# The first products of eight experts in fp32 instead of three fp16 products, with weight splitting moved between engines

## The diff under test

1. `hidden`: one fp32 product per expert and half from `w1` and `feat` replaces the three fp16 products. So `w1` is no longer split (one 1024-column piece less for ScalarE and for GpSimd), and `xh` and `xl` of this normed input are not made (one ScalarE copy and one VectorE operation per half). `hidden/0` waits for `feat` and for the transfer of the weights.
2. Weight pieces that ScalarE splits are now also scaled by ScalarE (a second `copy` of 512 columns per piece); GpSimd only subtracts. VectorE's own pieces stay as they were.
3. The context keys' multiplication by `q_scale*k_scale` moves from GpSimd to VectorE, which reads them from PSUM; ScalarE's copy of them is gone, and GpSimd keeps the multiplication by the norm.
4. The query halves get a buffer of their own, as `w1` now stays in use.
5. The four lists are reordered, and the idle products go from 135 to 108. `own.lin1` now stands ahead of `other.ca`, `own.hidden/0` ahead of `other.lin2`.

```diff
 PE_ORDER = """
-    set.idle/26/0 set.fold_w set.fold_bias own.x_turn own.fold set.context_kv set.idle/11/2 set.query_keys
-    own.n1_turn set.idle/2/3 other.x_turn other.fold own.scores set.idle/11/3 other.n1_turn set.ctx_turn
-    set.value_out other.scores own.probs_turn own.ca set.idle/21/0 other.probs_turn own.n2_turn
-    set.ctx_rows1 other.ca own.lin1 own.lin2 set.idle/10/4 set.ctx_turn1 set.idle/8/4 other.n2_turn
-    other.lin1 own.y_turn own.gate0 other.lin2 set.idle/9/2 own.hidden/0 own.hidden/1 own.out/0 own.hidden/2
-    own.out/1 own.hidden/3 own.out/2 own.hidden/4 other.y_turn own.out/3 other.gate0 own.hidden/5
-    own.hidden/6 own.out/4 own.out/5 own.hidden/7 own.out/6 own.out/7 other.hidden/0 other.hidden/1
-    other.out/0 other.hidden/2 other.out/1 other.hidden/3 other.hidden/4 own.lat_turn other.out/2
-    other.out/3 other.hidden/5 own.q_rows own.k_rows other.out/4 other.out/5 own.v_rows other.hidden/6
-    other.hidden/7 own.k_turn/0 own.k_turn/1 own.q_turn/0 other.out/6 own.q_turn/1 other.out/7 late.attn/0
-    late.attn/1 late.attn/2 other.lat_turn late.attn/3 other.k_rows late.attn/4 late.attn/5 other.v_rows
-    late.attn/6 other.k_turn/0 other.k_turn/1 late.attn/7 late.attn/8 late.attn/9 late.attn/10 late.attn/11
-    late.attn/12 late.attn/13 late.attn/14 late.attn/15 late.attn/16 late.attn/17 late.attn/18 late.wo_first
-    late.wo set.idle/37/2 late.z_turn late.route late.gate_up/0 late.gate_up/1 late.gate_up/2 late.gate_up/3
-    late.shared late.gate_up/4 late.comb1_turn late.gate_up/5 late.weights/1 late.weights/2 late.gate_up/6
-    late.gate_up/7 late.weights/3 late.down/1 late.down/2 late.down/3 late.weights/4 late.weights/5
-    late.gate_up/8 late.gate_up/9 late.weights/6 late.weights/7 late.gate_up/10 late.gate_up/11
-    late.weights/8 late.weights/9 late.down/4 late.down/5 late.down/6 late.down/7 late.weights/10
-    late.weights/11 late.gate_up/12 late.gate_up/13 late.weights/12 late.weights/13 late.gate_up/14
-    late.gate_up/15 late.weights/14 late.gate_up/16 late.weights/15 late.down/8 late.down/9 late.down/10
-    late.down/11 late.down/12 late.down/13 late.down/14 late.weights/16 late.down/15 late.turn_back
-    late.down/16
+    set.idle/22/0 own.x_turn set.fold_w set.fold_bias set.context_kv set.idle/3/1 own.fold set.idle/11/2
+    set.query_keys own.n1_turn other.x_turn other.fold own.scores set.ctx_turn set.value_out other.n1_turn
+    set.idle/5/1 other.scores own.probs_turn own.ca set.idle/14/0 other.probs_turn own.n2_turn set.ctx_rows1
+    own.lin1 other.ca own.lin2 set.idle/18/4 other.n2_turn set.ctx_turn1 other.lin1 own.y_turn own.gate0
+    own.hidden/0 other.lin2 own.hidden/1 own.out/0 own.hidden/2 own.hidden/3 own.out/1 own.out/2
+    own.hidden/4 own.hidden/5 own.out/3 other.y_turn own.hidden/6 other.gate0 own.hidden/7 own.out/4
+    own.out/5 other.hidden/0 own.out/6 own.out/7 other.out/0 other.hidden/1 other.hidden/2 other.hidden/3
+    other.out/1 own.lat_turn other.hidden/4 other.out/2 other.out/3 own.q_rows own.k_rows other.hidden/5
...
-BY_VECTOR = 9
+BY_VECTOR = 8
...
+        q16_rows = sb("q16_rows", [P, NT * H1 * 2 * D1], F16)
...
@@ -587,6 +590,9 @@
                     last.then_inc(attn0_psum[h], 1)
                 elif name == "probs_turn":
                     pe.wait_ge(attn0_dve[h], PROBS_READY)
+                    if h == OTHER and ROWS_FIRST:
+                        pe.wait_ge(ssc_ready, 2)
+                        pe.wait_ge(vc_ready, 1)
                     pe.wait_ge(*((vp_ready, 1) if h == OTHER else (ctx_feat, 1)))
                     for g in range(2):
                         for t in range(NT):
@@ -628,12 +634,11 @@
                     last.then_inc(gate_psum[h], 1)
                 elif name == "hidden":
                     if k == 0:
-                        pe.wait_ge(split_ready[h], 1)
-                        pe.wait_ge(low_done, 1 + [p for p in SPLIT_ORDER if p < FIRST_G].index(0))
+                        pe.wait_ge(feat_ready[h], 4)
+                        pe.wait_ge(slab_in[IN_E], 16)
                     if k >= 2:
                         pe.wait_ge(relu_ready[h], k - 1)
-                    mm3(one(bank(h, EXPERT[k % 2])), [W16("w1", s, k) for s in range(2)],
-                        [xh[:, h, :], xl[:, h, :]]).then_inc(h_psum[h], 1)
+                    mm(one(bank(h, EXPERT[k % 2])), W("w1", k), feat[:, h, :], start=True, stop=True).then_inc(h_psum[h], 1)
                 elif name == "out":
                     if k == 0:
                         pe.wait_ge(b2_ready, 16)
@@ -653,7 +658,7 @@
                     to_feat(5)
                 elif name in ("k_rows", "v_rows", "q_rows"):
                     nm, done = {"k_rows": ("Wk", k_psum[h]), "v_rows": ("Wv", v_psum[h]), "q_rows": ("Wq", q_psum)}[name]
-                    pe.wait_ge(split_ready[h], 2)
+                    pe.wait_ge(split_ready[h], 1)
                     pe.wait_ge(low_done, FIRST_G)
                     for t in range(NT):
                         if name == "v_rows":
...
@@ -845,7 +850,6 @@
                 elif name == "ctx_rows1":
                     act.wait_ge(ctx1_psum, KEYS1)
                     nc.scalar.activation(sqc, bank(1, SA), ACT.Square).then_inc(kc_copied, 1)
-                    copy(kcf, bank(1, SA)).then_inc(kc_copied, 1)
                 elif name == "ctx_scaled":
                     act.wait_ge(kcf_ready, 1)
                     copy(kc16[:, :, 0:D1], kcf.rearrange("p (h d) -> p h d", d=D1)).then_inc(kc_high, 1)
@@ -855,7 +859,10 @@
                     if piece > FIRST_G:
                         act.wait_ge(low_done_g, piece - FIRST_G)
                     act.wait_ge(slab_in[s], 16)
-                    copy(piece16(piece, 0), W(nm)[:, c0:c0 + cols], WS).then_inc(high_done, 1)
+                    copy(piece16(piece, 0), W(nm)[:, c0:c0 + cols], WS)
+                    if nm in ("Wk", "Wv"):
+                        act.wait_ge(ctx1_psum, VALUES1)
+                    copy(W(nm), W(nm), WS).then_inc(high_done, 1)
 
             def half(h, step):
                 name, k = named(step)
@@ -883,13 +890,12 @@
                 elif name == "y_turn":
                     act.wait_ge(nrmT_psum[h], 4)
                     copy(feat[:, h, :], bank(h, TR)[:, 0:SH]).then_inc(feat_ready[h], 1)
-                    copy(xh[:, h, :], bank(h, TR)[:, 0:SH], AS).then_inc(feat_ready[h], 1)
                 elif name == "hidden":
                     if k >= 2:
                         act.wait_ge(down_done[h], k - 1)
                     act.wait_ge(h_psum[h], k + 1)
                     nc.scalar.activation(er[:, h, k % 2, :], one(bank(h, EXPERT[k % 2])), ACT.Relu,
-                                         bias=W("b1")[:, k:k + 1], scale=DS).then_inc(relu_ready[h], 1)
+                                         bias=W("b1")[:, k:k + 1]).then_inc(relu_ready[h], 1)
                 elif name == "lat_turn":
                     act.wait_ge(nrmT_psum[h], 5)
                     act.wait_ge(foldT_ready, LNL_SCALED)
@@ -1033,11 +1039,9 @@
                 elif name == "ctx_scaled":
 
                     pool.wait_ge(rnc_ready, 1)
-                    pool.wait_ge(qks_ready, 1)
-                    pool.wait_ge(kc_copied, 2)
+                    pool.wait_ge(ssc_ready, 2)
                     k3 = kcf.rearrange("p (h d) -> p h d", d=D1)
-                    then(g.tensor_tensor(k3, k3, rnc[:, :].unsqueeze(2).broadcast_to([P, H1, D1]), ALU.mult))
-                    g.tensor_tensor(k3, k3, qks[:, :].unsqueeze(1).broadcast_to([P, H1, D1]), ALU.mult)\
+                    g.tensor_tensor(k3, k3, rnc[:, :].unsqueeze(2).broadcast_to([P, H1, D1]), ALU.mult)\
                         .then_inc(kcf_ready, 1)
                 elif name == "b2_parts":
                     g.memset(vt[:, :, :, D1:DV].rearrange("p t h d -> p (t h) d"), 1.0).then_inc(v_ones, 1)
@@ -1048,9 +1052,7 @@
                         pool.wait_ge(high_done, 1 + HIGH_ORDER.index(piece))
                     else:
                         pool.wait_ge(high_dve, 1 + piece - BY_VECTOR)
-                    if nm in ("Wk", "Wv"):
-                        pool.wait_ge(ctx1_psum, VALUES1)
-                    then(g.tensor_scalar(W(nm), W(nm), WS, 1.0, ALU.mult, ALU.mult))
+                        then(g.tensor_scalar(W(nm), W(nm), WS, 1.0, ALU.mult, ALU.mult))
                     g.tensor_tensor(piece16(piece, 1), W(nm), piece16(piece, 0), ALU.subtract)\
                         .then_inc(low_done if piece < FIRST_G else low_done_g, 1)
 
@@ -1211,6 +1213,9 @@
                 elif name == "ctx_unit":
                     dve.wait_ge(kc_copied, 1)
                     v.tensor_reduce(ssc[:, :], heads(sqc), AX.X, ALU.add).then_inc(ssc_ready, 1)
+                    dve.wait_ge(qks_ready, 1)
+                    v.tensor_tensor(heads(kcf), heads(bank(1, SA)), qks[:, :].unsqueeze(1).broadcast_to([P, H1, D1]),
+                                    ALU.mult).then_inc(ssc_ready, 1)
```

(75 more changed lines are left out.)

## What the kernel has to compute

```python
x = x + L0_xattn(ln(x), ctx)        # self attention that keeps only the diagonal, cross attention to 32
                                    # context rows (8 heads of 16), two-layer ReLU product (512 wide)
x = x + L0_ffn(ln(x))               # 8 experts, the best 2 weigh:
#   h = relu(einsum('nd,edh->neh', xf, w1) + b1);  eo = einsum('neh,ehd->ned', h, w2) + b2
#   out = einsum('ne,ned->nd', comb, eo)
x = x + L1_xattn(ctx, ln(x), mask)  # q = latents @ Wq; k, v = concat([ctx, latents]) @ Wkv;
                                    # l2norm of q and k per head, softmax over 32 + 512 rows, 8 heads of 64
x = x + L1_ffn(ln(x))               # 32 experts of 64 in 8 groups, the best 6 weigh, and a shared one
```

## Where the time went without the edit

| | |
|---|---|
| time, median of 3 runs | 143.37 us (142.88 to 144.48) |
| profiled execution, its own time | 143.01 us |
| span of its slowest core, which the profile shows | 141.2 us (all cores: 138.7 to 141.2) |
| busy: TensorE, VectorE, ScalarE, GpSimd | 122.8, 86.3, 71.2, 61.5 us |
| of TensorE, the 135 idle products | 18.6 us |
| mean granted TensorE clock, this core | 0.988 |
| input transfers | 7.61 MB, busy in the first 30 us |

### Profiler output for the unedited kernel

How to read it: one execution, slowest core, us unless ns; L and a number is a source line. 1 busy time by engine, 2 the same in 40 slices (tenths; PEclk the granted TensorE clock), 3 DMA queues, 4 the chain that set the end, 5 groups by cost and what they waited for, 6 DMA issues and landing times.

```text
span 141.2 us, 2576 instructions; the slowest of 8 cores (138.7 to 141.2 us)
## 1 busy us (share of the span) xinstructions
PE 122.8 (87%) x924; PEld 99.5 (70%) x924; DVE 86.3 (61%) x284; ACT 71.2 (50%) x147; POOL 61.5 (44%) x85
## 2 busy tenths in 40 slices
PE   7987799889555979999965899999998979999992
PEld 5663578479444959865654678989997966888981
DVE  5468887263989288977999529100133758767831
ACT  2014141642065027667996499986873428832510
POOL 3233501076899736673947603830054364820000
PEclk9999999999999599999999999999999999999999
DMA  5999899700000000000000000000000000000001
GB/s 133 224 287 337 299 335 245 302 0 0 5 0 1 2 0 0 2 5 2 0 0 0 5 0 0 0 5 0 0 0 5 0 0 0 0 7 2 0 0 37
DMA packets 2239, 7.91 MB, mean 56 GB/s; under 512 B 561, under 2 KB 1249, under 8 KB 1842
## 3 DMA queue, kind: packets, MB, share of 16 engines
q1 hardware_dynamic: 1888, 7.64, 17.7%
q10 hardware_dynamic: 338, 0.10, 0.3%
HBM read 7.61 MB, written 0.13 MB: 55 GB/s over the span
## 4 chain that ended last, share of the span: by engine, by line
PE 55%; POOL 16%; DVE 10%; ACT 7%; issue 6%; DMA 5%; SPq 1%; DVEq 0%; POOLq 0%
PE PS L694 9%; DMA s_RW<-rows 5%; PE PS L499 4%; PE PS L804 4%; PE PS L562 4%; PE PS L501 4%; PE PS L500 4%; PE PS L650 4%; POOL s_rstd L1060 3%; PE PS L507 3%; POOL s_nnq L1081 3%; POOL s_nnk L1075 3%; DVE s_nrm L1253 2%; PE PS L747 2%; PE PS L748 2%
## 5 line engine op out<-in xcount | busy, mean ns | idle before, releaser
L507 PE MATMUL PS<-s_still 128*128 128x256 f16 x135 | 18.6, 298 | 1.0 <-DVE s_still L1473 1.0
L955 ACT ACTIVATE s_pr<-PS,s_shift,s_rnk 128x256 f32<-128x256 f32 x32 | 16.2, 560 | 3.6 <-PE PS L748 3.5
L507 PEld LDWEIGHTS PS<-s_still 128*128 128x128 f16 x135 | 14.3, 108 | 3.8 <-DVE s_still L1473 1.0
L694 PEld LDWEIGHTS PS<-s_vt,s_pr 128*128 128x128 f32 x128 | 15.8, 191 | 1.4 <-ACT s_pr L955 0.4
L694 PE MATMUL PS<-s_vt,s_pr 128*128 128x65 f32 x128 | 16.5, 272 | 0.3 <-ACT s_pr L955 0.3
L1060 POOL TENSOR_TENSOR s_rstd<-s_mv,s_mhalf 128x2 f32<-128x2 f32 x12 | 8.5, 709 | 14.2 <-DVE s_mv L1247 14.1
L891 ACT ACTIVATE s_er<-PS,s_slab 128x256 f32<-128x256 f32 x16 | 7.3, 471 | 9.7 <-PE PS L501 9.5
L1053 POOL TENSOR_SCALAR s_gbuf<-s_gbuf 128x512 f32<-128x512 f32 (+1 forms) x9 | 5.3, 594 | 14.3 <-DVE s_gbuf L1225 11.6
L650 PE MATMUL PS<-s_slab,s_er 128*128 128x128 f32 x64 | 10.0, 281 | 1.6 <-ACT s_er L891 1.4
L1075 POOL TENSOR_TENSOR s_nnk<-s_ssk,s_mhalf 128x8 f32<-128x8 f32 x4 | 6.9, 1714 | 9.3 <-DVE s_ssk L1374 9.2
L650 PEld LDWEIGHTS PS<-s_slab,s_er 128*128 128x128 f32 x64 | 8.4, 191 | 2.7 <-ACT s_er L891 2.4
(11 more groups left out here) (260 smaller groups left out, 311.7 us busy)
## 6 DMA issues: line engine op xcount, KB each, us to landing
s_gbuf<-slab SPq DMA_DIRECT2D x1, 2176.0 KB, 17.9
s_slab<-slab SPq DMA_DIRECT2D x1, 1360.0 KB, 21.2
s_slab<-slab SPq DMA_DIRECT2D x1, 1024.0 KB, 12.5
s_slab<-slab SPq DMA_DIRECT2D x1, 768.0 KB, 8.4
s_RW<-rows SPq DMA_DIRECT2D x1, 532.0 KB, 6.6
s_slab<-slab SPq DMA_DIRECT2D x1, 516.0 KB, 10.2
s_slab<-slab SPq DMA_DIRECT2D x1, 404.0 KB, 4.7
s_X<-x SPq DMA_DIRECT2D x2, 128.0 KB, 3.6
```

The lines of the kernel that those rows point to most:

```text
L507: mm(PS[:, at, 0:SH], still[:, 0:P], still[:, :], start=True, stop=True)
L694: last = mm(PV[g][t][:, h % HG * DV:(h % HG + 1) * DV], both(pr[:, n % SLOTS, :], j)[:, tile(t)], vt[:, 2 * kp + j, h, :], start=False, st ...
L955: last = nc.scalar.activation(both(pr[:, k % SLOTS, :], j), both(SIM[SIM_BANK[k]], j), ACT.Exp, bias=shift[:, :], scale=rnk[:, hf, t, hd:h ...
```

## Forecast, written ahead of the run

Where the change acts, TensorE was taken as badly supplied, not short of work. Gains of 2.5 + 1.5 + 1 = 5 us at most, less about 1 us, leave 4 us: 139.4 us, range 137.0 to 142.3.

## Timing with the edit

Faster: a run takes 3.6% less time than it did.

The changed kernel takes 138.38 us (median of 4 runs, 138.04 to 138.84) against 143.6 us before (4 runs, 142.88 to 144.48): ratio 0.9636, 95% interval 0.9572 to 0.970. The profiled execution took 138.84 us.

What follows compares the result with a forecast made beforehand.

Steps and rivals of the forecast that it cites:

- a gain of 1 and a loss of 1: In the experts: perhaps 1 us gained by cheaper fp32 products; about 1 us off for ScalarE copies and norms on GpSimd.
- The experts start about 2.5 us sooner after the turn: First expert product waits only for the turned input, ahead of the other half's second product: some 2.5 us earlier.
- The early place of the first product: On TensorE, the first expert product goes ahead of the other half's second product; part of the 2.5 us term.
- The turn comes 1.5 us earlier: Own half's normed input: own.lin1 moves ahead of other.ca, and a 1.27 us GpSimd multiplication leaves the context keys' chain.
- Each expert product costs TensorE 0.22 us instead of 0.33: Experts' first products, fp32 for three fp16: 16 times 0.11 is 1.8 us, of which perhaps 1 us counts.
- ScalarE's eight added copies cost about 1 us: About 1 us taken off for the added ScalarE copies and the following query and key norms on GpSimd together.
- The clock as the strongest way to the other side: Fewer idle products, larger TensorE gaps before 45 us: two or three low-clock stretches, about 1.7 us each; 145 us.

## Looking back

### Why the time was forecast about right, and for partly wrong reasons

The measured 138.4 us lies 1.0 us below the forecast 139.4 and inside its range of 137.0 to 142.3. The main cause is the way to the own half's normed input, which was shortened from 16.07 to 12.56 us between the context products and the turn of that input (cores at full clock). It takes the new step order and the unloading of GpSimd together. On such cores the three stretches from the context products to the first query product take 36.58 us before, 36.46 with the fp32 products alone, 34.35 with the new order, 33.25 with the context keys' multiplication on VectorE as well, and 31.70 with the weight scaling on ScalarE.

That the sum came so near is partly luck. Of the 4.9 us won there, 3.5 came before the turn, where 1.5 were forecast, 2.5 behind it, as forecast, and 1.1 were lost in the rest of the experts, where the forecast had a gain of 1 and a loss of 1.

- **The experts start about 2.5 us sooner after the turn. Right size, reason right in part.** The stretch from the turn to an expert's first `out` product fell from 7.24 to 4.78 us. The fp32 products alone took 1.48 us off, as the low halves of weights and input are no longer waited for, which the forecast had named. The new order with them took off 0.98 more, which is what nine idle products at 0.11 us cost that stood in this stretch before and were taken out (with the fp32 products alone they run from 46.82 to 47.80 us, and the experts start behind them). The early place of the first product ahead of the other half's second product, on which the forecast also rested, gave nothing: put behind it again the stretch is 4.77 us and the kernel 137.08 us, 1.3 us less only as no core's clock fell in those executions.
- **The turn comes 1.5 us earlier. Right mechanism, too small.** It measured 3.51 us. The forecast named the own half's first ReLU-layer product (own.lin1) ahead of the other half's attention product (other.ca), which is worth 0.91 (with it behind again 0.92 are lost), and the context keys' multiplication leaving GpSimd, worth 0.84 in the new order. The forecast missed the rest. VectorE makes the context values and copies the turned context keys no longer between own.lin2 and the own half's next norm: 2.82 us lie between the two before and 1.39 after, and of this 1.43 the new order gives 0.59 and the keys' multiplication its 0.84. Two pairs of VectorE operations no longer meet GpSimd's splitting and scaling of weights: the first takes 0.61 us instead of 1.20, by the order, the second 0.60 instead of 0.99, by the scaling, which the stretch shows as 0.60 and 0.40. The last 0.17 us are the own half's reciprocal root, which GpSimd had queued behind a split. Together 0.91, 1.43, 0.60, 0.40 and 0.17 are the 3.51.
- **Each expert product costs TensorE 0.22 us instead of 0.33. Wrong sign.** It costs 0.43. The rows count instructions, and an fp32 product has two; four instructions of 128 columns in 0.45 us were two products and not four. So 16 products cost 1.6 us more and not 1.8 less. With the fp32 products alone the stretch from the first `out` to the queries grew from 13.27 to 14.62 us, and the kernel gained nothing (ratio 1.0047, 0.9986 to 1.0108). The Trainium skill, "FP8 and Floating Point Precision", section "TensorE Precision Notes", gives four passes for true fp32. The trace agrees: 0.43 us for 256 columns is 3.9 times the 0.11 us of one fp16 product of that width.
- **ScalarE's eight added copies cost about 1 us. Wrong.** They are part of the gain. With the scaling back on GpSimd the three stretches take 33.25 us instead of 31.70: the own half's normalising on VectorE takes 1.00 us beside it instead of 0.60, which is the 0.4 lost before the turn, and 1.16 are lost in the experts, where a reciprocal root of the other half waits behind it.
- **The clock as the strongest way to the other side. It came in part, and earlier, but only once on a core.** In the four executions of the changed kernel the clock fell on five, two, two and one of eight cores; in the profiled ones it fell at 15 to 25 us, and on two cores at 40 to 50 us before. The price was similar (140.8 to 141.2 us where a full-clock core took 139.1 to 139.7; 135.6 to 137.1 where one took 134.7 to 135.0). Two or three such stretches on one core, as feared, did not come. The number of idle products alone does not decide it: with the changed kernel's 108, the clock fell on no core in five of six executions of two variants that move one step of TensorE back, and on all eight cores in every execution of the one with the fp16 products back. The fastest core at full clock gained 4.4 us of span, which agrees with the interval of the timed runs, 4.3 to 6.1 us.

What the forecast did not see at all is an effect that can cost as much as its largest term. Some of VectorE's operations that read and write SBUF stop while GpSimd works. One unread GpSimd subtraction of 1.04 us put beside the own half's normalising, where GpSimd had been idle, made two VectorE operations take 2.26 us instead of 0.60 and cost 2.4 us of span. This is also why the fp32 products, worth nothing alone, carry most of the gain in the changed kernel. With three fp16 products put back, and the splitting of the first weights with them, it takes 143.55 us, ratio 1.0013 (0.9973 to 1.0053). TensorE is cheaper then, but GpSimd's subtraction of 2.60 us holds a cast of 0.22 us for 2.15 us, and the own half's normalising takes 1.92 us instead of 0.60: 1.93 and 1.32 us, by which the turn comes 3.25 us later. The three stretches lose 4.2 us; what the time loses beyond that goes with the clock, which fell on all eight cores in every execution. How much of this a better place for the split would save was not tried.

The changes do not add up. The order with the old operations is 2.2% slower than before (0.9 to 3.5%), with the split of the first weights at the one place tried; the new operations in the old order are 1.4% slower (0.5 to 2.4%), and both together 3.6% faster. In the old order the turn comes 2.3 us later with the new operations than with the fp32 products alone: 0.8 us as ScalarE's new copy of a weight piece waits 1.62 us for the context products, and the rest as two operations of VectorE are held beside GpSimd's splitting (1.64 us instead of 0.69, and 2.29 instead of 0.99). What in the new order adds 1.15 us to the rest of the experts was not looked into.

### What to carry to other kernels

When engines run fixed lists of steps, price an operation by what it stands in front of and beside, not by its own time: here a dearer TensorE product won in the new order, because it took 3.2 us of weight splitting (1.05 and 2.12) off GpSimd, beside which VectorE would have stood still. Judge operations and order together; either half of this change, as tried alone, would have been thrown away. And count instructions per product before reading a cost from a row.

### What the runs showed of the hardware

- A 128x128 `tensor_scalar` on VectorE from SBUF to SBUF (two in 0.60 us) and a cast (0.22 us) are held while a GpSimd operation runs: 2.26 and 2.15 us. The same normalising from PSUM is not: in the changed kernel two took 0.73 us beside a GpSimd multiplication (they begin at 33.50 us and it at 33.43), and in the kernel before two took 0.72 us at 24.74 us, where GpSimd was idle. The Trainium skill, "SBUF — State Buffer", section "Who interferes with whom", says that the two engines share a port pair as an exclusive lock, so that the loser blocks for a whole instruction. The run with one more GpSimd operation agrees: the pair ended at 40.85 us, after two GpSimd operations (38.52 to 40.67).
- An fp32 product of 256 columns occupies TensorE 0.43 us in two instructions, an fp16 one 0.11 us in one, at full clock.
- At full clock the stretches repeat to 0.02 us between cores of one kernel (from the context products to the turn the changed kernel takes 12.56, 12.57 and 12.58 us on three cores), so that parts of 0.2 us could be told apart that the timed medians do not resolve.
